# First attention stage: the third weighing of values moves ahead of the norm sums in TensorE's order

### What is the reference?

```
q, k, v = split(X @ w_qkv);  kk, vk = first two parts of X @ w_kvkv
# per head, over tokens n:
SK_n   = eye * sqrt(64) + sum over m <= n of outer(kk_m, vk_m)
norm_n = sqrt(sum(SK_n * SK_n)) + 1e-8
Qn_n   = q_n contracted with SK_n / norm_n
scores = rotary(Qn) @ rotary(k).T / sqrt(64), causal mask
out    = softmax(scores) @ v;  x = x + out @ w_out + b_out
```

### What was edited?

Two neighbouring steps of `SLOT` change places. Before, TensorE went W1, inc, W2; now it goes W1, W2, inc. The lists FIRST, SLOT_N and TAIL are derived from `SLOT` and change with it; TAIL has no inc. The orders of the other engines, the banks and the work stay the same.

```diff
-    SLOT = ("P0 T3 S0 P1 W3 inv P2 S1 L outs T0 P3 weights S2 Xn St Yi T1 Yj W0 Ys S3 T2 W1 inc W2").split()
+    SLOT = ("P0 T3 S0 P1 W3 inv P2 S1 L outs T0 P3 weights S2 Xn St Yi T1 Yj W0 Ys S3 T2 W1 W2 inc").split()
```

### Where does the old version spend its time?

The page is one execution under the profiler, slowest core; times in us unless marked ns, Lnnn a source line. Parts: engine busy times, 40 slices in busy tenths (PEclk is TensorE's granted clock), DMA queues, the critical chain, the costliest instruction groups (busy, mean ns, idle before and its releaser), DMA issues. The chain is left out here.

```text
span 3325.3 us, 125204 instructions
## 1 busy us (share of the span) xinstructions
PE 3088.2 (93%) x53104; PEld 2306.9 (69%) x53104; DVE 2475.0 (74%) x6181; ACT 1955.3 (59%) x4062; POOL 1244.3 (37%) x1036
## 2 busy tenths in 40 slices
PE   7999999999999998899879999999999999958999
PEld 5777777777777776677656666666666766636777
DVE  6777777777776776777668888888888888747776
ACT  4666666666666665566455555556555555515665
POOL 4333333333333332455513333333333333334555
PEclk9999999999999998999989999999999999979999
DMA  3000100010100000333300000000000000003333
GB/s 115 28 33 30 34 31 33 28 35 29 36 28 33 29 30 18 112 112 107 95 18 3 3 19 3 19 3 3 19 3 19 3 3 3 3 1 98 117 121 100
DMA packets 75973, 129.36 MB, mean 39 GB/s; under 512 B 11424, under 2 KB 21152, under 8 KB 75040
## 3 DMA queue, kind: packets, MB, share of 16 engines
q1 hardware_dynamic: 75424, 121.36, 11.3%
HBM read 85.15 MB, written 2.62 MB: 26 GB/s over the span
## 5 line engine op out<-in xcount | busy, mean ns | idle before, releaser
L704 ACT ACTIVATE a_prob<-a_s,a_shift,a_scale 128x128 f32<-128x128 f32 (+3 forms) x512 | 312.3, 615 | 248.3 <-DVE a_shift L801 244.6
L1848 POOL TENSOR_TENSOR ffn_weighed<-ffn_silu,ffn_shares 128x512 f32<-128x512 f32 x256 | 333.0, 1303 | 264.6 <-ACT ffn_silu L1812 242.5
L798 DVE TENSOR_REDUCE a_neg_max<-a_s 128x2 f32<-128x256 f32 (+3 forms) x256 | 209.4, 818 | 265.5 <-PE a_s L603 265.5
L1032 POOL TENSOR_TENSOR t_rstd<-t_var_eps,minus_half 128x4 f32<-128x4 f32 x96 | 97.7, 1018 | 629.0 <-DVE t_var_eps L1421 624.1
L1336 ACT COPY t_num<-t_n 128x512 f32<-128x512 f32 x96 | 56.3, 586 | 404.4 <-PE t_n L1124 403.9
L1964 DVE TENSOR_TENSOR ffn_ps_u<-ffn_weighed,ffn_ps_u 128x512 f32<-128x512 f32 x256 | 177.4, 693 | 155.2 <-POOL ffn_weighed L1848 152.9
L400 POOL CAST a_x_hi<-xT 128x512 fp32r<-128x512 f32 x65 | 39.7, 611 | 547.8 <-PE a_a L457 517.7
L1483 DVE TENSOR_TENSOR t_mixed<-t_s,upto 128x512 f32<-128x512 f32 x384 | 237.9, 682 | 6.7 <-PE t_s L1100 6.1
L1812 ACT ACTIVATE ffn_silu<-ffn_ps_g 128x512 f32<-128x512 f32 x272 | 163.5, 601 | 126.7 <-PE ffn_ps_g L1702 111.0
L692 ACT COPY a_probT<-a_t 128x128 f32<-128x128 f32 (+3 forms) x512 | 194.1, 436 | 66.1 <-PE a_t L618 64.9
L1797 ACT CAST ffn_h_hi<-ffn_ps_u 128x512 fp32r<-128x512 f32 x272 | 159.4, 586 | 124.5 <-DVE ffn_ps_u L1964 119.6
(11 more groups left out here) (233 smaller groups left out, 8929.6 us busy)
## 6 DMA issues: line engine op xcount, KB each, us to landing
ffn_shares<-ffn_spread SPq DMA_DIRECT2D x256, 256.0 KB, 3.2
a_k_swap<-a_k_own SPq DMA_DIRECT2D x128, 128.0 KB, 2.1
a_y_swap<-a_y_own SPq DMA_DIRECT2D x128, 128.0 KB, 2.0
staged<-in_pairs SPq DMA_DIRECT2D x8, 384.0 KB, 3.3
t_next<-in_t_w SPq DMA_DIRECT2D x12, 256.0 KB, 3.0
t_next_rows<-in_t_rows SPq DMA_DIRECT2D x6, 448.0 KB, 4.3
x<-in_x SPq DMA_DIRECT2D x8, 256.0 KB, 6.1
out<-x SPq DMA_DIRECT2D x8, 256.0 KB, 3.7
```

Of the source, the lines that this page charges most:

```text
L704: nc.scalar.activation(prob[c % 2][h][:, 0:(c + 1) * P], ps[f"s{h}"][:, 0:(c + 1) * P], ACT.Exp, bias=shift[:, k:k + 1], scale=scale[slot. ...
L798: nc.vector.tensor_reduce(neg_max[:, two], ps_s[:, :, 0:(c + 1) * P], AX.X, ALU.max, negate=True).then_inc(s["negs"], 1)
L1848: nc.gpsimd.tensor_tensor(weighed[n % 2][:], silu[n % 2][:], shares[k % RING][:], ALU.mult).then_inc(weighed_done, 1)
```

### How long did it take before?

| What | Before |
|---|---|
| Time, median of 3 runs | 3319.8 us (3316.48 to 3322.89) |
| Time of the profiled execution | 3327.17 us |
| Its span | 3325.3 us |
| TensorE matmul busy (PE) | 3088.2 us, 93% |
| VectorE busy (DVE) | 2475.0 us, 74% |
| ScalarE busy (ACT) | 1955.3 us, 59% |
| GpSimd busy (POOL) | 1244.3 us, 37% |
| Stage a, 36 to 1310 us: PE busy | 1242.59 us of 1274.00 |
| Same stretch: DVE, ACT busy | 911.31 us, 831.45 us |
| Same stretch: granted TensorE clock | 0.99 |

### Did it help?

New time over old: 1.0076, so slower.

| | Before | After |
|---|---|---|
| Time, median | 3318.14 us (4 runs, 3314.93 to 3322.89) | 3343.53 us (4 runs, 3341.79 to 3343.97) |
| Ratio to before | | 1.0076, 95% interval 1.0061 to 1.0091 |
| Profiled execution, time | 3327.17 us | 3341.79 us |
| Its span | 3325.3 us | 3340.0 us |

What follows compares the result with a forecast made beforehand. It took TensorE, hardly resting in the 64 first-stage slots, as the bound. A loss of 16 to 20 us less a gain of 3 to 6 us made 14 us more: 3334 us, range 3321 to 3345 us.

Steps and rivals of the forecast that it cites:

- The direction and its cause: End of W1 in ordinary first-stage slots: W2 put first waits for ScalarE's two copies, 0.3 us idle; slower, chance 0.68.
- The loss in an ordinary slot: Ordinary first-stage slots: TensorE idle 0.3 us, VectorE's rotation about 0.4 us later; 0.3 to 0.4 us lost a slot.
- The gain in the slots with a weight split: Slots where VectorE splits the next weights: W2 fits into TensorE's 1.50 us scan wait; 3 to 6 us gained in all.
- forecast loss of 16 to 20 us: Some 52 slots of the first attention stage, each losing 0.3 to 0.4 us: 16 to 20 us lost.
- forecast of 14 us: Whole kernel: loss less gain is 10 to 17 us more, 14 us in the likeliest case.
- The time on the other side: Ordinary slots hide the 0.3 us in slack behind W2, only the long waits' gain is left: near 3314 us.

### Why was the prediction right in its direction and low in its size?

The terms used here: TensorE runs a fixed list of steps in each of 64 slots. W2 weighs the values with exponentials that ScalarE copies after T2; inc sums the columns of VectorE's scan for the norms; P0, T3, S0 and P1 are the first steps of the next slot. VectorE takes the sums of inc in its norm step, and behind that makes the rotated query, which S0 needs. A slot is ordinary if VectorE doesn't split new weights in it.

**The direction and its cause held.** The forecast was that W2 would find its operands missing when W1 ends, since inc had covered ScalarE's copies. The main cause of the 25.4 us is this wait: TensorE's waits for the copies rose from 3.2 us in 10 cases to 29.9 us in 64, and VectorE's query came late behind them. Where T2 was moved ahead of S3, so that the copies were done in time, the kernel with the changed order took 3320.7 us against 3320.4 us of the kernel before. The same move with the old order brought nothing (3325.0 us).

**The loss in an ordinary slot was mis-sized.** The prediction had 0.3 to 0.4 us a slot; the runs show 0.57 us, from 19.36 to 19.93 us. It saw both parts, 0.3 us of idle TensorE and 0.4 us of delay of VectorE's norm step and rotation. The larger of them sets the slot, not a value between them, and it was put too low. W2 and inc end 0.36 us later, and T3 starts 0.35 us later. But VectorE executes in order with its norm step at the head, so the rotation behind it, which does not need the sums, started 0.57 us later; S0 waits for the rotation's query, and P1 starts 0.57 us later. With y_cos, the first product of the rotation, put ahead of the norm step, so that VectorE has work during its wait, the kernel took 3328.8 us instead of 3343.5 us, and the slot 19.66 us. So TensorE's idle time alone would cost about 0.3 us of the slot, and VectorE's order adds 0.27 us. The idle time was also put too low: W2 starts 0.15 us after the copies' end (797.48 + 0.86 = 798.34, start at 798.49), where 0.04 us had been taken. This is most of what the 0.4 us for VectorE lacked.

The Trainium skill, page "PSUM — Partial Sum Buffer", section "Engine vs sequencer instructions", says that the queues of ScalarE, VectorE and GpSimd are strict FIFO; the trace agrees, with 24.8 us in 53 cases of VectorE waiting before the norm step while y_cos, whose input was ready, stood behind it.

**The gain in the slots with a weight split came by another way than forecast.** The prediction gave 3 to 6 us for W2 running inside the wait for the scan (1.50 us in the slot that it showed). W2 does run there, but by itself this is worth nothing: in four of the seven slots S0 starts 4.64 us after the scan's start after the change and 4.65 us before it. From the scan on VectorE sets the pace there, through the exponentials that T3 needs and through the query that S0 needs. In the other three, of the kernel before, the granted TensorE clock fell to 0.50 for 3.41 us after TensorE had waited 1.87 to 2.04 us for the scan; matmuls of 0.40 us took 0.63 us, and P1 started about 1.37 us late. With W2 inside the wait the clock stayed at 1.00. That spared 4.1 us in the profiled execution, within the 3 to 6 us forecast, but the prediction did not have the clock: its figure is right by luck. Two more kernels bear it out, both with T2 moved ahead of S3: with inc ahead of W2 the clock fell in three of the seven slots, with W2 ahead of inc in none. How often it falls in the executions timed without a profile isn't known.

**The sum.** A slot in which nothing is disturbed lost 0.57 us or a little more, and 55 of the 63 intervals between scans are of this kind (43 ordinary ones, 7 that end at a weight split, 5 of the first pair of heads). That makes 31 us as an estimate, and 31.1 us is the distance from the fastest of all runs of the kernel before (3312.4 us) to the changed kernel (3343.5 us). The forecast loss of 16 to 20 us was too low by a third or more. The median distance is only 25.4 us because the kernel before had disturbed slots, which the changed kernel hides. In the profiled executions the slots of before that were stretched, mostly by long scans, take back about 12 us of the 31 us, and the intervals behind a weight split 5.4 us, the 4.1 us of the clock among them; what is left is close to the 13.8 us that the changed one took more between its first scan and its last, of the 14.6 us by which these executions differ. So the forecast of 14 us was low, and the measured time came inside the predicted range with the help of something returned that it had not counted. The time on the other side, 3314 us by slack behind W2 in ordinary slots, had no basis: S0 came 0.56 us later there.

**What isn't settled.** The profiled execution of before had 17 of its 64 scans stretched beyond 1.4 us, the one after 4, and the changed kernel with y_cos ahead of the norm step 3. The kernels with T2 ahead of S3, whose undisturbed slots are as short as before, had 10 in either order of W2 and inc, and 20 with y_cos moved as well. So in these traces, one execution of each, many long scans go with the short slot and not with the order of inc and W2. How many there are in the executions that were timed without a profile can't be seen. The clock has a share too: over the 31 runs of the kernel before, its mean over the whole program goes from 0.974 in the slowest (3330.9 us) to 0.980 in the fastest (3312.4 us).

### What carries over to other kernels?

When two steps of an engine that has no idle time change places, compare when the operands of each are ready, not how long the steps are: the step in between may be what covers another engine's copy. Then follow the delayed result to the engine that takes it: if that engine waits for it at the head of its queue, everything behind it, needed by it or not, is late as well, and putting independent work in front can return half of the loss. And filling a wait that is visible on the busiest engine brings nothing if what comes next on it hangs on the same late producer, unless the idle time also makes TensorE's clock fall: look at the granted clock behind each long wait.

### What did the runs show of the hardware that was not expected?

VectorE's scan took from 1.22 us to 1.83 us for the same 128x512 elements in the kernel before. It is long when GpSimd's addition for the keys (L424) still runs as it starts. Of the kernel before, a stretched slot and an undisturbed one (timeline; SPq is the DMA queue):

```profile
270.46 1.74 SPq L355 DMA_DIRECT2D a_k_swap<-a_k_own  x1
...
275.26 1.28 POOL L424 TENSOR_TENSOR a_keys<-a_k_cos,a_k_sin 128x512 f32<-128x512 f32 x1 [0.17 <-POOL a_k_sin L420]
...
275.88 1.74 DVE L772 TENSOR_TENSOR_SCAN a_zk_upto<-ones,a_zk 128x512 f32<-128x512 f32 x1
...
277.67 0.43 PE L575 MATMUL a_a<-twos_own,a_zk_upto 128*32 128x2 f32 x32 [0.56 <-DVE a_zk_upto L772]
```

```profile
430.19 0.60 SPq L355 DMA_DIRECT2D a_k_swap<-a_k_own  x1
...
434.38 1.27 POOL L424 TENSOR_TENSOR a_keys<-a_k_cos,a_k_sin 128x512 f32<-128x512 f32 x1 [0.68 <-DVE a_k_cos L738]
...
435.60 1.23 DVE L772 TENSOR_TENSOR_SCAN a_zk_upto<-ones,a_zk 128x512 f32<-128x512 f32 x1
```

In the first the addition overlapped the scan by 0.66 us (to 276.54, from 275.88), and the scan took 0.51 us longer; with the order of before, TensorE then stood idle for 0.56 us. In the second the overlap is 0.05 us and the scan is short. The six traces have 78 scans above 1.3 us, and in all of them the excess over 1.22 us is the time from the scan's start to the end of the GpSimd instruction that was running then, less 0.14 to 0.16 us; overlaps of up to 0.14 us lengthened no scan. The opposite order stands in the first slot, where the addition starts behind the scan: there the scan keeps its 1.22 us, and the addition takes 2.03 instead of 1.27 us.

```profile
33.76 1.22 DVE L772 TENSOR_TENSOR_SCAN a_zk_upto<-ones,a_zk 128x512 f32<-128x512 f32 x1
34.01 2.03 POOL L424 TENSOR_TENSOR a_keys<-a_k_cos,a_k_sin 128x512 f32<-128x512 f32 x1 [0.17 <-POOL a_k_sin L420]
```

So whichever of the two starts first goes through, and the other waits for it. The Trainium skill, page "SBUF — State Buffer", section "Who interferes with whom", says that a VectorE instruction with two SBUF inputs contends with a GpSimd instruction that reads SBUF, that the port pair which they share is an exclusive lock, and that the order of issue decides who blocks. The traces agree, for this scan of two SBUF inputs too, and in both orders; no run moved the addition away from the scan.

Why GpSimd is late has more than one source. In the stretched slot above the DMA issue took 1.74 us instead of 0.60 us. But of the 19 scans above 1.3 us in the kernel before, only 11 stand behind a DMA issue longer than 1 us, and at least three such issues were followed by a short scan. What makes the issue long was not tried.
